# One recommendation kernel: one more table looked up by matmul, interactions rearranged through DRAM, copies merged

### What is the reference?

```python
e = jnp.stack([tbl_0[ids[:, 0]], ..., tbl_25[ids[:, 25]]], axis=1)
all_vecs = jnp.concatenate([dense_proj[:, None, :], e], axis=1)      # 2048 x 27 x 128
interactions = jnp.einsum('bnd,bmd->bnm', all_vecs, all_vecs)
rows, cols = np.triu_indices(27, k=1)                                # 351 pairs
z = jnp.concatenate([dense_proj, interactions[:, rows, cols]], axis=1)
h = jnp.concatenate([z, r_dense_proj], axis=1)
h = jnp.maximum(h @ W_top1 + b_top1, 0.0)     # 607 x 512
h = jnp.maximum(h @ W_top2 + b_top2, 0.0)     # 512 x 256
y = h @ W_top3                                # 256 x 1
```

### What does the change do?

- The table 1, of 1250 rows, joins the hot set: eight hot tables, 18 cold ones. Its one-hot matrix has ten blocks of 125 rows instead of eight.
- X has 27 columns a sample, without padding. ScalarE copies the whole block of four gram matmuls (107 partitions x 416) into G with one instruction, diagonal blocks and the rest.
- The triangle transposes, the packing into Zt and the z transposes are gone. SyncE stores the four diagonal blocks of G to a DRAM buffer with 4 DMAs and loads the pairs from there with 26 DMAs, one for each row of the triangle, so that they land with pairs on partitions. This is done for each tile of 128 samples.
- A one-hot half-table is one VectorE instruction over all its blocks instead of four; the ids are read as integers from SBUF, without a copy to PSUM.
- The row indices of all cold tables are loaded at the start, in two DMAs. The buffer of gathered rows holds one tile instead of two. Hot tables and ids are loaded by SyncE in turn.
- The bias of the first layer is a row of its weights, against a row of ones in z; the h1 evacuation writes the high part directly.
- There is no loop: all eight chunks are written out, in 8 slots a tile.

```diff
-NS = 32
-HOT = (3, 8, 10, 12, 14, 15, 21)
+HOT_ROWS = ((3, 1000), (8, 1000), (10, 1000), (12, 1000), (14, 1000), (15, 1000), (21, 1000), (1, 1250))
+HOT = tuple(t for t, _ in HOT_ROWS)
...
+SLOTS = 8
...
+IDS = 4
+STAGES = 5
...
+Z_N = ((0, 1, 2, 3, 4, 18), (5, 6, 7, 8, 9, 10, 11, 24), (12, 13, 14, 15, 16, 17, 19, 20, 21, 22, 23, 25))
...
+XT_AT = {2: (0,), 4: (1,), 6: (2,), 7: tuple(range(3, TB))}
+Z_STEP, DENSE_STEP = 2, 3
+MLP_EVEN = {4: ("h1", 0), 5: ("h1", 1), 6: ("h1", 2), 7: ("h1", 3)}
+MLP_ODD = {4: ("h2", 0), 5: ("h2", 1), 7: ("y", 0)}
+MLP_ORDER = (("h1", 0), ("h1", 1), ("h1", 2), ("h1", 3), ("h2", 0), ("h2", 1), ("y", 0))
...
+        rows = sb("rows", [P, NC, D])
+        X = sb("X", [P, 2, CHUNK * NV])
+        G = sb("G", [P, GM, GT])
...
+        z_dram = nc.dram_tensor("z_dram", (2, J, NM, NM, GT), F32, kind="Internal").ap()
...
+            def load_ids(c, q):
+                k = NH * c + q
+                if k >= IDS:
+                    sp.wait_ge(onehot_ready, 2 * (k - IDS) + 2)
+                sp.dma_start(ids_b[0:KP, k % IDS:k % IDS + 1, :],
+                             ids_rows[c:c + 1, q:q + 1, :].broadcast_to([KP, 1, CHUNK])
+                             ).then_inc(ids_loaded[k % IDS], 16)
...
+            def load_table(q):
+                if q >= STAGES:
+                    sp.wait_ge(hot_lo_ready, q - STAGES + 1)
+                sp.dma_start(hot_raw[0:KP, q % STAGES, 0:KT[q] * D],
+                             hot_tables[q].rearrange("(p k) d -> p (k d)", k=KT[q])).then_inc(hot_loaded[q], 16)
...
+            def turn_z(T):
+                if T >= 2:
+                    sp.wait_ge(z_ready, T - 1)
+                sp.wait_ge(gram_in_g, STEPS * (T + 1))
+                for j in range(J):
+                    sp.dma_start(z_dram[T % 2, j, :, :, :],
+                                 G[j * NV:j * NV + NM, j * NM:(j + 1) * NM, :]).then_inc(g_stored, 16)
+                sp.wait_ge(g_stored, 16 * J * (T + 1))
+                for n, (k, at) in Z_AT.items():
+                    sp.dma_start(by_sample(z_raw[at:at + NM - n, k, half(T)]),
+                                 z_dram[T % 2, :, n, n:NM, :].rearrange("j m g -> m j g")
+                                 ).then_inc(z_loaded[T % 2], 16)
+            sp.dma_start(idx_sb[:, 0, :], idx[:, 0, :]).then_inc(idx_loaded[0], 16)
...
+            for T in range(NTILE):
+                c, t = divmod(T, TILES)
+                ahead = [(c + 1 + (q + IDS) // NH, (q + IDS) % NH) for q in range(4 * t, 4 * t + 4)]
+                ahead = [(cc, q) for cc, q in ahead if cc < CHUNKS]
+                for cc, q in ahead[:2]:
+                    load_ids(cc, q)
+                if t == 0 and c + 2 < CHUNKS:
+                    load_dense(c + 2)
+                turn_z(T)
+                for cc, q in ahead[2:]:
+                    load_ids(cc, q)
             sp.wait_ge(y_sb_ready, 1)
...
+            for T in range(NTILE):
+                if T < 2:
+                    pool.wait_ge(idx_loaded[T], 16)
+                for b in range(TB):
+                    if T > 0:
+                        pool.wait_ge(xt_done, TB * (T - 1) + b + 1)
+                    for q in batch(b):
+                        pool.indirect_dma_start(rows[:, q, :], None, cold_tables[q],
+                                                bass.IndirectOffsetOnAxis(ap=idx_sb[:, T, q:q + 1], axis=0)
+                                                ).then_inc(gathered[b], 16)
...
+            def hot_piece(c, q, part):
+                k = NH * c + q
+                pe.wait_ge(onehot_ready, 2 * k + part + 1)
+                if part == 0 and k >= 1:
+                    pe.wait_ge(hot_in_x, k)
+                acc = ps_hot[:, 0:CHUNK]
                 for w in (tab_hi, tab_lo):
-                    if is_first(c) and part == 0:
-                        pe.wait_ge(hot_hi_ready if w is tab_hi else hot_ready, q + 1)
-                    for k in range(HALF):
-                        last = nc.tensor.matmul(ps_hot[:, 0:CHUNK], w[0:KP, q, part * HALF + k, :],
-                                                onehot[0:KP, part, k, :],
-                                                start=(part == 0 and k == 0 and w is tab_hi),
-                                                stop=(part == 1 and k == HALF - 1 and w is tab_lo))
+                    if c == 0 and part == 0:
+                        pe.wait_ge(hot_hi_ready if w is tab_hi else hot_lo_ready, q + 1)
+                    for i in range(KT[q] // 2):
+                        last = nc.tensor.matmul(acc, w[0:KP, K0[q] + part * (KT[q] // 2) + i, :],
...
-                    last = nc.tensor.matmul(ps_g[0:GM, b % 2, i * J * NM:(i + 1) * J * NM],
-                                            four.rearrange("p j n -> p (j n)")[:, 0:GM], four[:, :, 1:NV],
+                    four = x_tile(T)[:, s0:s0 + J, :]
+                    last = nc.tensor.matmul(ps_g[0:GP, b % 2, i * GM:(i + 1) * GM],
+                                            four.rearrange("p j n -> p (j n)")[:, 0:GP], four[:, :, 1:NV],
                                             start=True, stop=True)
...
-            def triangle(c):
-                pe.wait_ge(gram_in_g, STEPS * TILES * (c + 1))
-                for i, turns in enumerate(TRI):
-                    if i < 2 and not is_first(c) and not is_last(c):
-                        pe.wait_ge((h2_ready, y_ready)[i], (M2, 1)[i] * c)
-                    elif i >= 2:
-                        pe.wait_ge(xt_in_x, TB * (TILES * (c + 1) + (not is_last(c))) + i - 3)
-                    for o, turn in enumerate(turns):
-                        two = G[0:GM, 2 * turn:2 * turn + 2, :].rearrange("p m g -> p (m g)")
-                        last = nc.tensor.transpose(tri_bank(c, i)[:, o * P:o * P + GM], two, ident[0:GM, 0:GM])
-                    last.then_inc(tri_done, 1)
 
             def three_passes(acc, w_hi, w_lo, x_hi, x_lo, start, stop):
...
-                    width = (P, K3)[i]
-                    for j in range(J):
-                        last = nc.tensor.transpose(bank[0:width, j * P:(j + 1) * P],
-                                                   Zt[:, j, P * i:P * i + width], ident[:, :])
-                    last.then_inc(z_done, 1)
...
+            for T in range(NTILE):
+                c, t = divmod(T, TILES)
+                if T == TILES:
...
+                for s in range(SLOTS):
+                    if c + 1 < CHUNKS:
+                        hot_piece(c + 1, *divmod(SLOTS * t + s, 2))
+                    if 2 * s < STEPS:
+                        gram(T, 2 * s)
+                        gram(T, 2 * s + 1)
+                    if T + 1 < NTILE:
+                        for b in XT_AT.get(s, ()):
+                            turn(T + 1, b)
+                    if mlp_at(T, s):
+                        mlp_item(c - 1, *mlp_at(T, s))
...
-            def gram_evac(c, t, b):
-                act.wait_ge(gram_done, STEPS * (TILES * c + t) + b + 1)
-                g0 = GT * t + GG * b
-                for j in range(J):
-                    rows_j = slice(NS * j, min(NS * (j + 1), GM))
-                    last = nc.scalar.copy(
-                        G[rows_j, :, g0:g0 + GG],
-                        ps_g[rows_j, b % 2, 0:GG * J * NM]
-                        .rearrange("p (i m) -> p m i", i=GG)[:, NM * j:NM * (j + 1), :])
-                last.then_inc(gram_in_g, 1)
...
+            def gram_evac(T, b):
+                act.wait_ge(gram_done, STEPS * T + b + 1)
+                if b == 0 and T > 0:
+                    act.wait_ge(g_stored, 16 * J * T)
+                nc.scalar.copy(G[0:GP, :, GG * b:GG * (b + 1)],
+                               ps_g[0:GP, b % 2, 0:GG * GM].rearrange("p (i q) -> p q i", i=GG)
+                               ).then_inc(gram_in_g, 1)
+            def z_item(T):
+                u = T // TILES
+                act.wait_ge(z_loaded[T % 2], 16 * ZDMAS * (T // 2 + 1))
+                if u > 0:
+                    act.wait_ge(h1_done, M1 * u)
+                nc.scalar.copy(z_hi[:, 0:ZK, half(T)], z_raw[:, :, half(T)]).then_inc(z_hi_ready, 1)
...
-                    nc.scalar.activation(h1_f[:, i % 2, :], bank[:, 0:CHUNK], ACT.Relu,
-                                         bias=b1_sb[:, i:i + 1]).then_inc(h1_f_ready, 1)
-                    act.wait_ge(h1_f_ready, M1 * u + i + 1)
-                    nc.scalar.copy(h1_hi[:, i, :], h1_f[:, i % 2, :]).then_inc(h1_hi_ready, 1)
+                    nc.scalar.activation(h1_hi[:, i, :], bank[:, 0:CHUNK], ACT.Relu).then_inc(h1_hi_ready, 1)
...
+            def onehot_piece(c, q, part):
+                k = NH * c + q
+                n = KT[q] // 2
                 if part == 0:
-                    dve.wait_ge(ids_loaded[slot], 16 * count)
-                    nc.vector.tensor_copy(ps_ids[0:KP, slot, :], ids_b[0:KP, slot, :]).then_inc(ids_used, 1)
-                    dve.wait_ge(ids_used, NH * (c - 1) + q + 1)
```

(181 more changed lines are left out.)

453 lines of the change are left out of this document (159 added, 294 removed).

### What did one profiled run look like?

One profiled execution on the slowest core, in us unless ns is written; L12 is line 12 of the kernel. 1 busy time (PEld: TensorE's weight loads), 2 busy tenths in 40 slices (PEclk: granted clock), 3 DMA queues, 4 the chain that ended last, 5 costly groups with the idle time before them and its releaser, 6 DMA issues.

```text
span 428.4 us, 9301 instructions
## 1 busy us (share of the span) xinstructions
PE 360.2 (84%) x3001; PEld 350.3 (82%) x3001; DVE 270.0 (63%) x718; ACT 279.0 (65%) x895; POOL 290.7 (68%) x311
## 2 busy tenths in 40 slices
PE   0303789998999999959999899988999799977976
PEld 0303689998999999959999899978998799976975
DVE  1611999899677957558577947676669647521052
ACT  2102549888677967648768957677668757786852
POOL 6777567777777777777777777777777777773000
PEclk9999999999999999989999999989999989999989
DMA  5544525443233323332333223322232312121000
GB/s 108 167 154 160 167 64 151 111 93 79 66 79 89 78 67 79 77 86 63 79 76 83 79 63 80 81 75 74 67 87 71 86 51 67 50 56 32 0 2 1
DMA packets 23394, 34.27 MB, mean 80 GB/s; under 512 B 8796, under 2 KB 16723, under 8 KB 23352
## 3 DMA queue, kind: packets, MB, share of 16 engines
q0 software_dynamic: 9728, 19.94, 20.4%
q1 hardware_dynamic: 11882, 9.17, 7.3%
q10 hardware_dynamic: 1742, 4.63, 3.2%
HBM read 33.72 MB, written 0.01 MB: 79 GB/s over the span
## 4 chain that ended last, share of the span: by engine, by line
PE 34%; POOL 29%; issue 16%; DVE 8%; DMA 6%; ACT 4%; POOLq 1%; SPq 0%; DVEq 0%; ACTq 0%
POOL rows L400 29%; PE ps_g L450 10%; PE ps_hot L419 10%; DVE onehot L689 5%; DMA X<-ids_rows 4%; PE ps_xt L434 4%; PE ps_m L470 3%; PE ps_m L472 3%; PE ps_m L471 3%; ACT G L582 2%; DMA rows<-tbl,idx_sb 2%; DVE Zt L304 1%; DVE tab_lo L781 1%; PE ps_m L484 1%; ACT Zt L304 1%
## 5 line engine op out<-in xcount | busy, mean ns | idle before, releaser
L400 POOL DMA_INDIRECT rows<-tbl,idx_sb x304 | 290.0, 954 | 98.9 <-issue 89.9
L689 DVE TENSOR_SCALAR onehot<-ps_ids,row_no 125x256 fp32r<-125x256 f32 x392 | 161.7, 476 | 44.1 <-PE ps_hot L419 40.8
L582 ACT COPY G<-ps_g 32x104 f32<-32x104 f32 (+1 forms) x512 | 121.0, 236 | 39.0 <-PE ps_g L450 31.0
L450 PE MATMUL ps_g<-X 128*122 128x104 f32 x1024 | 130.1, 272 | 11.6 <-ACT G L582 6.0
L450 PEld LDWEIGHTS ps_g<-X 128*122 128x122 f32 x1024 | 121.5, 190 | 14.1 <-ACT G L582 8.1
L419 PE MATMUL ps_hot<-onehot,tab_hi 125*128 125x256 f32 x448 | 83.3, 310 | 37.6 <-issue 18.9
L419 PEld LDWEIGHTS ps_hot<-onehot,tab_hi 125*128 125x128 f32 x448 | 62.9, 197 | 40.1 <-issue 20.6
L419 PE MATMUL ps_hot<-onehot,tab_lo 125*128 125x256 f32 x448 | 73.7, 288 | 1.2 <-DVE tab_lo L781 1.2
L419 PEld LDWEIGHTS ps_hot<-onehot,tab_lo 125*128 125x128 f32 x448 | 63.3, 196 | 1.5 <-DVE tab_lo L781 1.5
L434 PE MATMUL ps_xt<-ident,rows 128*128 128x128 f32 x304 | 47.3, 276 | 11.1 <-DMA rows<-tbl,idx_sb 10.3
L573 ACT COPY X<-ps_xt 128x512 f32<-128x512 f32 (+1 forms) x80 | 45.2, 566 | 7.8 <-PE ps_xt L434 6.1
(11 more groups left out here) (73 smaller groups left out, 315.4 us busy)
## 6 DMA issues: line engine op xcount, KB each, us to landing
ids_b<-ids_rows SPq DMA_DIRECT2D x49, 125.0 KB
rows<-tbl,idx_sb POOLq DMA_INDIRECT x304
X<-tbl ACTq DMA_DIRECT2D x7, 500.0 KB
dense_x<-dense_t SPq DMA_DIRECT2D x8, 128.0 KB
G<-ids_rows SPq DMA_DIRECT2D x1, 375.0 KB
idx_sb<-idx SPq DMA_DIRECT2D x16, 9.5 KB, 3.2
h_f<-w_dense SPq DMA_DIRECT2D x1, 256.0 KB, 2.9
h<-w_dense SPq DMA_DIRECT2D x1, 256.0 KB, 3.2
```

Source lines behind the costliest of these rows:

```text
L400: pool.indirect_dma_start(rows[:, t, q, :], None, cold_tables[q], bass.IndirectOffsetOnAxis(ap=idx_sb[:, x, t, q:q + 1], axis=0)).then_inc ...
L450: last = nc.tensor.matmul(ps_g[0:GM, b % 2, i * J * NM:(i + 1) * J * NM], four.rearrange("p j n -> p (j n)")[:, 0:GM], four[:, :, 1:NV], s ...
L582: last = nc.scalar.copy(G[rows_j, :, g0:g0 + GG], ps_g[rows_j, b % 2, 0:GG * J * NM] .rearrange("p (i m) -> p m i", i=GG)[:, NM * j:NM * ( ...
L689: last = nc.vector.tensor_scalar(onehot[0:KP, part, k, :], ids, row_no[0:KP, kk:kk + 1], None, ALU.is_equal)
```

### How long did it take before?

| what | value |
|---|---|
| time, median of 3 runs | 430.44 us (428.75 to 431.45) |
| span of the profiled execution | 428.4 us |
| PE (TensorE matmul) busy | 360.2 us, 84% |
| POOL (GpSimd) busy | 290.7 us, 68% |
| ACT (ScalarE) busy | 279.0 us, 65% |
| DVE (VectorE) busy | 270.0 us, 63% |
| chain that ended last, by engine | PE 34%, POOL 29%, issue 16%, DVE 8%, DMA 6%, ACT 4% |
| DMA | 34.27 MB, 23394 packets, mean 80 GB/s |

### What did the forecast say?

It took GpSimd's gathers and TensorE as nearly full at once in the steady part. Its sum was 430.4 - 20 (gathers) - 4 (grams) - 4.5 (packing) + 19 (z trip) - 2 (head) = 419 us, range 400 to 462 us.

### Did it help?

New time over old: 1.0147, so slower.

The changed kernel takes 437.0 us (median of 4 runs, 433.92 to 438.42) beside 430.21 us for the kernel before (428.75 to 431.45): ratio 1.0147, 95% interval 1.0114 to 1.018, so it is 1.5% slower. The profiled execution has a span of 435.4 us, before 428.4 us.

What follows compares the result with a forecast made beforehand.

Steps and rivals of the forecast that it cites:

- the head as -2 us: Start of the kernel: interleaved tables and ids and cheaper one-hots save time, GpSimd's wait for the single rows buffer costs; counted -2 us.
- The -20 us for the gathers: GpSimd, steady part: one table made hot removes 16 gathers at 1.25 us each, 20 us.
- the z trip fits under a tile: Steady part: storing G and loading z through DRAM, 19 us, barely fits under a tile of 22.5 us.
- The z trip as +19 us in the tail: End of the kernel: 30 SyncE issues of 0.46 us and two landings of 2.6 us stand exposed once, 19 us.
- 4.5 us for packing: Tail: the last chunk's packing and z transposes, from 407.2 to 411.8 us, go away, saving 4.5 us.
- 4 us for the grams: Last tile: eight gram steps go from about 1.1 to 0.6 us, saving 4 us.
- The rival: Every tile: loads at 0.6 us an issue or landing late make the trip over 24 us, some 465 us; slower by over 1%: 0.31.
- TensorE's work about cancels: TensorE gains 160 one-hot matmuls and loses 16 turning transposes and 168 of triangle and z, about no net change.
- The merged copy: ScalarE: 512 small copies of 236 ns become 128 of an estimated 0.5 us, paying only in the last tile.

### Why was the prediction wrong?

The forecast was 419 us, 2.6% faster; it came out 437.0 us, 1.5% slower. Its terms fall into two parts. Up to the last gather it counted 20 us less for the gathers and 2 us less for the head; the last gather started 0.5 us later than before. From there to the end it counted 10.5 us more, and that part took 6.5 us more. So the first part missed by 22.5 us, and the second by 4 us the other way.

**The main cause.** The buffer of gathered rows was cut from two tiles to one. The second tile's rows are transposed only beside the first tile's grams, from 72.6 us on, and until then GpSimd had no room for the third tile's. It waited 25.1 us for TensorE's transposes, 19.9 us of it at once, until 73.4 us. With its waits for indices that makes 26.2 us, where the kernel before waited 9.0 us: 17.2 us more, while the gathers and their issue fell by 16.8 us. The wait took back what the 16 removed gathers gave: the last gather starts at 390.0 us, before at 389.5 us. Both directions were run. One tile of rows in the otherwise unchanged kernel before made it 14.3 us slower (444.45 us), with the last gather at 404.0 us. Two tiles in the changed kernel, with the low parts of the hot tables left out to make room, brought it to 425.67 us with the last gather at 368.0 us; a control that left out the same low parts but kept one tile took 433.88 us. By the ratios the buffer alone is thus worth some 10 us of the 18 us between forecast and result.

**The step that failed: the head as -2 us.** The prediction named this wait ("the single rows buffer makes GpSimd wait there") and then counted the head as a gain, without pricing the wait. Its size could be read from the trace of before: the first tile's rows were all gathered by 27 us and their transposes began at 45.3 us, 18 us later. Done that way for the kernel before with one tile, the sum gave 441 to 444 us, and the run gave 444.45 us. In the changed kernel the first tile is transposed from 28.1 us on, and the long wait falls on the third tile's gathers, so this working gives the size there and not the place. The head itself did not get shorter either: the first grams start at 66 us, before at 60 us. One more table is loaded and looked up before them; no run shows whether that is all of the 6 us.

**The -20 us for the gathers** was right as a spacing, 1.25 us from one to the next in both kernels; with some gathers that took longer (964 ns in the mean, before 954 ns) the sum fell by 16.8 us. It would have been paid only in part even with the buffer. TensorE was held by another chain, z through DRAM, then ids behind it in the same SyncE queue, then the one-hots, at 43.5 us a chunk; with the buffer alone the last gather came 22 us earlier and the time fell by 11 us. The prediction checked that the z trip fits under a tile, but not what else stands in that queue. With the ids alone moved to ScalarE's queue, VectorE's wait for them fell from 67.3 to 4.4 us and the kernel took 433.76 us, not clear of the changed kernel. With the two-tile buffer and the ids on ScalarE's queue together it took 414.56 us, 3.6% faster than before, and TensorE was busy in all of a 40 us window. That kernel leaves the low parts out; whether a kernel that keeps them has room for two tiles of rows, no run shows.

**The z trip as +19 us in the tail, less 4.5 us for packing and 4 us for the grams, net 10.5 us.** The 19 us stood for storing G and loading z back at the end: 30 issues of 0.46 us and two landings of 2.6 us. The measured net is 6.5 us, but the terms are off both ways. The issues took 0.38 us each (9.91 us for 26) and not 0.46, and after the last one z was there in 1.2 us and not 2.6, so from the end of the grams to z ready took 14.9 us and not 19. The last tile's grams took 7.7 us (395.6 to 403.4 us) instead of 9.7 us (393.9 to 403.6 us), a gain of 2 us and not 4. Part of that is the clock: from 395.6 to 398.6 us the granted clock was 0.55 and some 16 of the 64 matmuls were done, and the others took 4.7 us at 1.00. In the kernel with two tiles of rows, where TensorE didn't wait for the last rows, all 64 took 6.45 us at 1.00, still above the 8 x 0.6 = 4.8 us of the forecast. The 12 perceptron matmuls just ahead, which the kernel before has too, stood 0.21 us apart instead of 0.12 and took 1.2 us more, so the grams ended at nearly the same time as before. With the last tile's loads of z shared between two queues, the gap from the grams to the perceptron fell from 16.1 to 12.4 us and the kernel took 431.59 us.

**The rival** that the prediction gave for slower, a z trip of over 24 us in every tile, did not happen; in the middle of the run the issues of one trip went from 208.8 to 223.6 us, some 16 us with the last landing. Its own sum was off as well: 430 + 16 x 3.5 - 20 + 5 makes 471 us, not 465, and either lies above the stated range. The time ended on the slower side by a way that was not among the rivals.

**What was right.** TensorE's work about cancels, 356.6 us against 360.2 us. The merged copy was estimated at 0.5 us and took 0.507 us. ScalarE lost 79 us and VectorE 62 us of work, and outside the last tile none of that was seen to pay, as said: GpSimd and TensorE were the limits.

### What carries over to other kernels?

A buffer's depth is priced where the consumer is late, and here that was the head: take the time at which the producer has filled it and the time at which the piece that blocks it is consumed, both from the trace and in the new order of work, and put the difference in the sum. Follow every wait of an in-order queue, also of one that only issues DMAs: the small loads that stand behind a long batch are late by the whole batch. Where two limits lie close together, removing one shows little; test them together before you call one harmless.

### What did the runs show of the hardware?

- The gram matmuls got faster with a narrower stationary tile, which the prediction did not count. The moving operand kept 104 columns, and the stationary one went from 122 to 107. On a busy TensorE the next group starts 1.44 us after 16 of them, 90 ns each (from 240.37 us); in the kernel before it starts 0.84 us after 8, 105 ns each (from 241.67 us). The group's busy time fell from 130.1 to 109.1 us. The Trainium skill, page "TensorE: Matmul & The Clock Gate", section "LDWEIGHTS (loading the stationary operand)", gives the load time as the columns over 1.2, in ns: an estimate of 102 ns for 122 and 89 ns for 107. The trace agrees with both. The samples also lie closer together in X, 27 columns apart instead of 32, and no run separates the two.
- Issuing is not always small. The last tile's 26 loads of z, 0.5 to 13 KB each, cost SyncE 9.91 us; from two queues 13 each took 5.39 and 5.51 us at the same time. The Trainium skill, page "DMA: Bandwidth & Descriptors", section "Issuing engines are not separate DMA queues", says that several issuing engines save only the sequencers' time, usually small beside the DMA. The first half agrees, with 3.7 us less from the grams to the perceptron; for loads this small the second does not, since the issue was 9.91 of the 14.9 us of the trip.
- A wait ahead of matmuls is paid for twice. After waiting 11.5 us for z, TensorE's perceptron matmuls started 0.21 us apart, and were 0.12 us apart from 425.7 us on. The granted clock was 0.50 from 419.5 to 425.5 us, which is the level of 1.2 GHz, and 1.00 from 425.7 us, the level of 2.4 GHz. Some 30 matmuls at 0.09 us more make 2.7 us; in the kernel before it was 12 such matmuls, from 411.81 to 414.33 us, at 0.53. Together with the slower grams the two tails have these windows, before and after (busy us and count for PE, PEld, DVE, ACT, POOL, then granted clock, DMA share, GB/s):

```profile
391.00:429.00 38.00, 30.15 (x228) 28.00 (x227) 10.17 (x32) 21.75 (x75) 0.00 (x0) 0.94 0.01 3
...
391.00:436.00 45.00, 26.79 (x183) 25.94 (x183) 6.21 (x16) 10.38 (x23) 0.00 (x0) 0.73 0.07 15
```

- One ScalarE copy of 107 x 416 elements (507 ns) replaces four of 32 x 104 (236 ns each), for the same 416 elements a partition: about half of the time, and it carries the blocks off the diagonal too. One VectorE one-hot of 125 x 1024 (1.25 us) replaces four of 125 x 256 (476 ns each), about two thirds of the time; there the operands changed as well, ids as integers from SBUF instead of floats from PSUM, and no run separates that from the merging.
